# Two-block products for groups 4 and 5, z rounded in memory of its own, tile 1 finished in halves, and new splits and orders

## The edit

The x tiles and the context are joined in one input tensor (same transfers). The 8 products of the Hadamard step in each of steps 4 and 5 write 256 columns instead of 512, and VectorE crosses those two steps afterwards. Tile 0's rounded z goes to memory of its own instead of over `part`, so a round needs fewer last bits. The maximum of tile 1 is taken in two halves, and tile 1's down product goes into two banks of 256 columns. GpSimd takes a power once at the start with a dummy value. The idle products fall from 37 calls to 8. The engines' shares and orders of the weight work, of the context's blocks and of z are new, and so is the order of the steps on TensorE.

```diff
-CTX_RESTORED_BY = ("dve", "pool", "pool", "act")
-OUTPUT_BY = ("dve", "pool")
-LAST_BIT_BY = ("pool", "pool", "pool", "dve")
+CTX_RESTORED_BY = ("act", "pool", "pool", "pool")
+OUTPUT_BY = ("pool", "pool")
+LAST_BIT_BY = ("dve", "dve", "pool", "pool")
...
+SUMMED_BY = (("vector", "scalar", "scalar", "scalar", "vector"),
+             ("scalar", "scalar", "scalar", "vector", "scalar"),
+             ("scalar", "scalar", "scalar", "vector", "scalar"))
+ROUNDED_BY = (("scalar", "gpsimd", "gpsimd", "gpsimd"),
+              ("gpsimd", "gpsimd", "vector", "scalar", "scalar", "scalar", "vector", "vector"),
+              ("gpsimd", "scalar", "scalar", "scalar"))
...
-        DOWN = tuple((t, 0, D) for t in range(T))
-        Z_ORDER = [GROUPS * t + g for t in range(T) for g in (0, 2, 1, 3)]
+        DOWN = ((0, 0, D), (1, 0, D // 2), (1, D // 2, D // 2))
+        Z_ORDER = [3, 2, 1, 0, 4, 6, 5, 7]
...
+        NARROW = 6
...
-            last_bits_wait(engine, t, 2 + 2 * (g % 2))
+            last_bits_wait(engine, t, (0, 2, 1, 3).index(g) + 1)
...
+            pool.memset(pow_warm[:, 0:1], 4.0).then_inc(powers_made, 1)
+            pool.wait_ge(powers_made, 2)
+            pool.tensor_tensor(pow_warm[:, 1:2], pow_warm[:, 0:1], minus_half[:, 0:1], ALU.pow)
...
+            def maximum_half(half):
+
+                low, high = slice(512 * half, 512 * (half + 1)), slice(1024 + 512 * half, 1536 + 512 * half)
+                dve.wait_ge(mag_done, GROUPS - 1 + half)
+                if half:
+                    dve.wait_ge(am2_done, 2)
+                dve.tensor_tensor_reduce(mag[:, low], mag[:, low], mag[:, high], 1.0, am2_low if half else 0.0, ALU.add, ALU.max,
+                                         accum_out=am2[:, 1:2] if half else am2_low).then_inc(am2_done, 1)
...
-                if s < GROUPS:
+                if s < NARROW:
...
-            keep_warm(14)
             ctx_turned(0)
-            keep_warm(3)
             ctx_spread(0)
             ctx_turned(1)
+            ctx_spread(1)
             gates_spread_out()
-            keep_warm(3)
-            ctx_spread(1)
             transpose_x(0)
-            keep_warm(1)
-            transpose_x(1)
-            keep_warm(5)
-            attend(1, 0)
+            keep_warm(4)
             attend(0, 0)
             attend(0, 1)
+            transpose_x(1)
+            attend(0, 2)
+            attend(0, 3)
+            w_spread(0)
+            attend(1, 0)
             attend(1, 1)
...
             transpose_z(4)
             transpose_z(6)
             down(1, 0)
+            down(2, 0)
             transpose_z(5)
+            down(2, 1)
             down(1, 1)
             transpose_z(7)
             down(1, 2)
+            down(2, 2)
             down(1, 3)
+            down(2, 3)
```

More of the change, by code:

```diff
@@ L108, in tiles, with blocks_of @@
             return ap.rearrange("p (t n) -> p t n", t=n)
+        def blocks_of(ap):
+            return ap.rearrange("p (g n) -> p g n", g=4)
         XW = T * D
@@ L237, in output_made, with part_wait @@
             return {"dve": x1_dve, "pool": x1_pool}[engine], OUTPUT_BY[:t + 1].count(engine)
-        def part_made(t, n):
-            return (cross_done, 2 * n) if t == 0 else (pair_done, GROUPS * t + n)
+        NARROW = 6
+        def part_wait(engine, t, n):
+            crossed = min(n, 2) if t else n
+            engine.wait_ge(cross_done, 2 * GROUPS * t + 2 * crossed)
+            if n > crossed:
+                engine.wait_ge(pair_done, GROUPS * t + n)
         def last_bits_wait(engine, t, n):
@@ L254, in last_bit_made, with rounded_to @@
             t, g = turn(n)
[L255 to L257 removed]
+            last_bits_wait(engine, t, (0, 2, 1, 3).index(g) + 1)
+        def rounded_to(n):
             t, g = turn(n)
[L260 removed]
+            return z_round[t][:, g, :]
         def rounded_z(n):
[L264 removed]
+            return rounded_to(n).bitcast(I16)[:, 0:512]
         def codes_z(n):
[L268 removed]
+            return rounded_to(n).bitcast(BF16)[:, 512:1024]
         def turned_z(n):
@@ L299, in read_out @@
             if kind == "down":
-                return final_done, 2 * (n + 1)
+                return final_done, (2, 3, 4)[n]
             return kept_y(n) if n % 2 == 0 else (pair_done, n + 1)
@@ L314, in _ @@
                     sp.dma_start(quarter(raw, m, k), w[k]).then_inc(w_loaded[m][k], 16)
-            for n, (t, first, size) in enumerate(DOWN):
+            for t in range(T):
                 for half in range(2):
-                    own = slice(first + size // 2 * half, first + size // 2 * (half + 1))
-                    sp.wait_ge(final_done, 2 * n + half + 1)
+                    own = slice(D // 2 * half, D // 2 * (half + 1))
+                    sp.wait_ge(final_done, 2 * t + half + 1)
                     sp.dma_start(out[:, t, own], x_sb[:, t, own]).then_inc(out_stored, 16)
-            sp.wait_ge(out_stored, 2 * 16 * len(DOWN))
+            sp.wait_ge(out_stored, 2 * 16 * T)
         @block.gpsimd
@@ L386, in cross @@
                 before = paired.rearrange("p (a b n) -> p a b n", a=2, b=2)
-                after = part[:, 0, 1024 * (s // 2):1024 * (s // 2 + 1)].rearrange("p (a b n) -> p a b n", a=2, b=2)
+                t, g = turn(s)
+                after = part[:, t, 1024 * (g // 2):1024 * (g // 2 + 1)].rearrange("p (a b n) -> p a b n", a=2, b=2)
                 pool.wait_ge(pair_done, s + 1)
@@ L405, in round_z @@
                 last_bit_made(pool, n)
-                pool.tensor_scalar(over_part(n), z[:, t, own], sq2[:, t:t + 1], ROUND, ALU.mult, ALU.add).then_inc(zr_pool, 1)
+                pool.tensor_scalar(rounded_to(n), z[:, t, own], sq2[:, t:t + 1], ROUND, ALU.mult, ALU.add).then_inc(zr_pool, 1)
             first_rsqrt(0)
+            ctx_scaled(1)
+            x_diagonal(0)
             first_rsqrt(1)
-            x_diagonal(0)
-            x_diagonal(1)
             signed(0, 5)
-            ctx_scaled(1)
-            signed(5, 10)
             ctx_scaled(3)
             ctx_dequantised(1)
+            x_diagonal(1)
             ctx_dequantised(2)
-            w_round(0, 0)
+            ctx_dequantised(3)
+            signed(5, 10)
+            w_round(0, 1)
+            first_output(0)
+            second_rsqrt(0)
+            w_round(0, 2)
+            second_rsqrt(1)
             w_round(0, 3)
[L420 to L423, removed]
+            w_clamp(0, 3)
             w_clamp(0, 2)
-            first_output(1)
[L426 to L432, removed]
+            w_round(1, 0)
+            w_round(1, 1)
+            w_clamp(1, 7)
+            cross(1)
+            last_bit(0, 1)
+            last_bit(0, 3)
+            w_clamp(2, 1)
+            w_round(2, 0)
+            first_output(1)
+            w_clamp(2, 2)
             w_clamp(2, 3)
@@ L548, in magnitude @@
                 own = slice(512 * first, 512 * (first + n))
-                act.wait_ge(*part_made(T - 1, first + n))
+                part_wait(act, T - 1, first + n)
                 act.activation(mag[:, own], part[:, T - 1, own], ACT.Abs).then_inc(mag_done, n)
@@ L584, in _ @@
             centred(1)
+            gates_limited()
             first_squares(1)
             x_scaled(0)
+            ctx_scaled(0)
+            ctx_step(0)
             x_step(0)
[L588 to L592, removed]
             ctx_step(1)
             ctx_scaled(2)
+            ctx_step(2)
+            gates_kept()
+            ctx_dequantised(0)
+            x_scaled(1)
+            ctx_step(3)
+            x_step(1)
             keep_xT(0)
-            ctx_step(2)
+            w_abs(0, 1)
+            w_abs(0, 2)
             keep_xT(1)
-            w_abs(0, 0)
-            w_abs(0, 2)
-            ctx_step(3)
             w_abs(0, 3)
[L602 to L605, removed]
+            w_round(0, 0)
+            w_abs(1, 0)
             high_h2(0)
+            w_abs(1, 1)
             high_h2(1)
-            w_abs(1, 1)
             w_abs(1, 2)
@@ L613, in _ @@
             quant(1)
-            w_round(1, 1)
             w_round(1, 3)
+            silu(3)
+            w_round(1, 4)
+            keep_xqT(1)
             silu(0)
+            silu(2)
             silu(1)
[L618 to L622, removed]
+            w_round(1, 5)
             high_part(0)
+            silu(4)
             high_part(1)
-            w_abs(2, 0)
+            w_abs(2, 1)
+            w_abs(2, 4)
             high_part(2)
             high_part(3)
-            w_abs(2, 1)
-            silu(4)
+            w_abs(2, 2)
             keep_y(2)
-            w_abs(2, 2)
+            w_abs(2, 0)
             silu(5)
             silu(6)
-            w_abs(2, 3)
-            w_abs(2, 4)
             high_part(4)
+            w_round(2, 1)
             high_part(5)
             silu(7)
-            high_part(6)
-            w_round(2, 0)
             keep_y(4)
             w_round(2, 2)
+            high_part(6)
+            round_z(3)
+            round_z(2)
```

(149 more changed lines are left out.)

90 lines of the change are left out of this document (36 added, 54 removed).

## The program it belongs to

```python
def reference(x, ctx_2048, g_xattn, g_ffn, w_gate, w_up, w_down):
    # _L0_xattn_ref: both operands rounded to fp8 per block of 128, then einsum('emk,enk->emn')
    x = x + jnp.tanh(g_xattn[0]) * _L0_xattn_ref(_layernorm(x, axis=-1), ctx_2048)
    # h_bitlinear(x, w): x turned by a Hadamard transform along its last axis and rounded to 8 bits
    # by its row's maximum; w rounded to -1, 0, 1 by its mean magnitude; then the product
    gate = h_bitlinear(h, w_gate); up = h_bitlinear(h, w_up)      # h = _layernorm(x), 512 wide
    x = x + jnp.tanh(g_ffn[0]) * h_bitlinear(silu(gate) * up, w_down)   # 2048 wide inside
    return x                                                     # x is (4, 512, 512), float32
```

## Baseline

| what | before |
| --- | --- |
| time, median of 2 runs (range) | 95.32 us (95.09 to 95.54) |
| the profiled execution: its time, its slowest core's span | 94.47 us, 92.7 us |
| busy in that span: PE, DVE, ACT, POOL | 80.5, 70.9, 70.9, 36.6 us |
| idle products (L1097, each is two passes) | 74 instructions, 14.7 us |
| first gate product (L1179) starts | 40.08 us |
| granted TensorE clock, mean of a core | 0.802 to 0.830 |

### Its profile

How to read it: one execution, slowest core, us unless ns; L and a number is a source line. 1 busy time by engine, 2 the same in 40 slices (tenths; PEclk the granted TensorE clock), 3 DMA queues, 4 the chain that set the end, 5 groups by cost and what they waited for, 6 DMA issues and landing times.

```text
span 92.7 us, 1268 instructions; the slowest of 8 cores (91.4 to 92.7 us)
## 1 busy us (share of the span) xinstructions
PE 80.5 (87%) x376; PEld 55.8 (60%) x376; DVE 70.9 (77%) x157; ACT 70.9 (77%) x116; POOL 36.6 (40%) x58
## 2 busy tenths in 40 slices
PE   4990099999969999999999999998999999947950
PEld 4990089995425888844467976465768886413310
DVE  1036987999749996989968889999996949986430
ACT  2498959669999999789969999967796879056500
POOL 1002999808307999963040000492499000000000
PEclk9999555569988888888888888888888888888886
DMA  1989999999999999999800000000000000000303
GB/s 20 249 204 307 320 336 325 332 343 357 350 322 343 329 361 340 340 343 332 325 7 0 7 0 0 0 0 0 0 0 0 0 7 0 0 4 0 113 0 113
DMA packets 3465, 14.89 MB, mean 161 GB/s; under 512 B 386, under 2 KB 1154, under 8 KB 1922
## 3 DMA queue, kind: packets, MB, share of 16 engines
q1 hardware_dynamic: 3312, 14.75, 48.1%
q10 hardware_dynamic: 146, 0.07, 0.3%
HBM read 14.29 MB, written 0.52 MB: 160 GB/s over the span
## 4 chain that ended last, share of the span: by engine, by line
PE 61%; ACT 12%; DVE 10%; issue 8%; DMA 4%; POOL 1%; DVEq 1%; POOLq 0%
PE bank L1179 10%; PE bank L1235 9%; PE bank L1101 9%; ACT ternary L442 6%; PE bank L1097 6%; PE bank L1137 6%; PE bank L1138 6%; DMA x_sb<-x_dram 4%; PE bank L1119 4%; DVE raw L860 3%; PE bank L1130 3%; PE bank L1145 3%; PE bank L1151 2%; PE bank L1222 2%; DVE a_sb L832 2%
## 5 line engine op out<-in xcount | busy, mean ns | idle before, releaser
L442 ACT ACTIVATE ternary<-raw 128x2048 bf16<-128x2048 f32 (+1 forms) x12 | 18.5, 1546 | 0.0
L1179 PE MATMUL bank<-ternary,xqT 128*128 128x512 bf16 x64 | 18.0, 437 | 0.0
L1097 PE MATMUL bank<-ones 128*128 128x128 f32 x74 | 14.7, 362 | 1.3 <-DVE cam L665 1.3
L1097 PEld LDWEIGHTS bank<-ones 128*128 128x128 f32 x74 | 13.7, 272 | 2.0 <-DVE cam L665 1.3
L367 POOL TENSOR_SCALAR ternary<-raw,cols 128x2048 int16<-128x2048 f32 (+1 forms) x5 | 9.5, 1912 | 8.2 <-DVE cols L760 8.2
L447 ACT ACTIVATE ternary<-raw,cols 128x2048 int16<-128x2048 f32 (+1 forms) x8 | 12.3, 1576 | 0.2 <-DVE cols L760 0.2
L1137 PE MATMUL bank<-had_w,hi 128*128 128x256 f32 (+1 forms) x32 | 12.3, 398 | 0.0
L1179 PEld LDWEIGHTS bank<-ternary,xqT 128*128 128x128 bf16 x64 | 6.6, 109 | 8.2 <-issue 8.0
L1138 PE MATMUL bank<-had_w,lo 128*128 128x256 f32 (+1 forms) x32 | 11.3, 368 | 0.0
L372 POOL TENSOR_SCALAR ternary<-ternary 128x2048 bf16<-128x2048 int16 (+1 forms) x5 | 8.9, 1787 | 4.0 <-ACT ternary L447 3.9
L1235 PE MATMUL bank<-ternary,raw 128*128 128x512 bf16 x32 | 9.1, 436 | 0.0
(11 more groups left out here) (122 smaller groups left out, 152.2 us busy)
## 6 DMA issues: line engine op xcount, KB each, us to landing
raw<-w_gate_dram SPq DMA_DIRECT2D x4, 1024.0 KB, 13.3
raw<-w_up_dram SPq DMA_DIRECT2D x4, 1024.0 KB, 23.4
raw<-w_down_dram SPq DMA_DIRECT2D x4, 1024.0 KB, 31.7
ctx_sb<-ctx_t_dram SPq DMA_DIRECT2D x4, 256.0 KB, 6.4
x_sb<-x_dram SPq DMA_DIRECT2D x2, 256.0 KB, 4.1
out_dram<-x_sb SPq DMA_DIRECT2D x4, 128.0 KB, 1.9
ident<-identity_dram ACTq DMA_DIRECT2D x1, 64.0 KB, 4.0
had<-hadamard_dram SPq DMA_DIRECT2D x1, 64.0 KB, 6.8
```

The lines of the kernel that those rows point to most:

```text
L442: act.activation(share(ternary, m, i), share(raw, m, i), ACT.Abs, accum_out=wpart[:, SHARES * m + i:SHARES * m + i + 1]).then_inc(summed[" ...
L1097: pe.matmul(bank[7][:, 0:P], ones[:, :], ones[:, :], start=True, stop=True)
L1179: last = pe.matmul(dst[:, :], xqT[:, k, P * t:P * (t + 1)], ternary[:, m, at:at + D], start=(k == 0), stop=(k == KB - 1))
```

## On the chip

The changed kernel takes 87.14 us (median of 11, 86.92 to 87.41); the kernel before, run beside it, 94.38 us (median of 10). The profiled execution took 86.91 us with a span of 85.1 us.

The account below looks back on a forecast made before the run. TensorE's work was taken to set the time from the first gate product on, with a chain through the attention ahead. Gains of 2.1, 1.0, 0.5 and 1.0 us sum to 4.6; 95.3 less 4.6 gives 90.7; predicted 90.8 us, range 88.4 to 93.8.

Parts of the forecast that it names:

- The step that failed: From the first gate product at 40.08 us to the last down product, TensorE hardly pauses, so its work sets the time.
- Two-block products: Hadamard step: 16 products of 512 columns halved, mean from 466 to 330 ns, 0.13 us each, 2.1 us in all.
- Earlier codes of tile 1: Tail: halved maximum, earlier round and VectorE without the z copy cut TensorE's waits of 0.83 and 0.38 us by about 1.0 us.
- The last addition: End: with the down product in halves, one final addition of 0.48 us follows the last product instead of two, 0.5 us.
- The front: Before the gate products: GpSimd restores the last context block, removed idle products free TensorE's queue, attention may start slow; 1.0 us net.
- The risk named as the strongest: Attention's 16 passes without idle products: each about 0.4 us longer, 6.5 us, giving 97.5 us; slower by over 2% 0.09.

## Afterwards

### Why the prediction was wrong

**The main cause is TensorE's granted clock.** Of the 7.2 us, about 4 us come from the clock staying at 1.00 (2.4 GHz) where it had fallen to 0.81 near 25 us, and about 3 us from the rest of the change. The kernel before, unchanged, has cores of both levels: 92.0 us is the median span of those at 0.81 (132 cores), 88.0 us of those that kept 1.00 (50 cores), and the one execution of it in which no core fell took 91.01 us against 94.11 us in the median of its group. All 96 cores seen of the changed kernel kept 1.00, with a median span of 85.0 us. 92.0 less 88.0 is 4.0 us of clock (3.1 us by that one execution), 88.0 less 85.0 is 3.0 us of all else. In the changed kernel the level would cost more: with idle calls put back, or with steps 4 and 5 wide, its cores at 0.81 took 88.8 to 90.6 us against 84.5 to 85.6 us for the others, 4.3 to 5.6 us. That the change keeps the clock up was seen on two chips: a variant of it had 0 of 32 cores at 0.81 where the kernel before had 30 of 56 (4 idle calls more), another 2 of 32 where it had 64 of 72 (steps 4 and 5 wide).

**The step that failed** is the first: the prediction took the 0.81 of the profile as given, let TensorE's work at that level set the time from 40 us to the end, and asked of the idle products only whether the attention would start slowly. It had no term for the clock after the attention. It took the clock of 0.93 from 20 to 30 us only as a sign for the attention's start, but that is a mean: the clock was 1.00 until 26 us and 0.83 in the microsecond behind it. In place of that missing term the runs showed 4.0 us from the clock. The forecast of 90.8 us lies 3.7 us above the 87.14 us measured, and 4.0 us of that are the clock; the other errors nearly cancel: the start of 95.3 us, the median of two runs, was 0.9 us above the 94.38 us of ten, while the sum of 4.6 us was 1.4 us more than the 3.2 us (7.2 less 4.0) left for its terms. (The sum itself gives 90.7 us; 0.1 us was added without a reason.) The terms, one by one:

- **Two-block products, 2.1 us forecast: 0.6 us.** The changed kernel with steps 4 and 5 wide again took 87.84 us in the median, and its cores at full clock 85.6 instead of 85.0 us. At 1.00 TensorE isn't full between 50 and 70 us: in the kernel before with 4 idle calls a core at 1.00 has TensorE busy 18.38 of the 20 us and VectorE 19.76, and VectorE got the crossing.
- **Earlier codes of tile 1, 1.0 us forecast: 1.6 us at equal clocks.** At 0.81 the kernel before waited 0.83, 0.38 and 0.49 us behind tile 0's down product. At 1.00 the down product is shorter and the waits grow to 1.71, 0.42, 0.67 and 0.24 us, 3.04 us in all, since tile 0's down product takes 3.45 instead of 4.20 us while tile 1's first codes on VectorE and ScalarE are ready for TensorE as late behind its start as before (5.2 against 5.0 us). The changed kernel waits 0.09 and 0.56 us there and has a new wait of 0.82 us ahead of the last transposes of tile 0's z: 1.47 us, 1.6 us less. The halved maximum, the earlier round and the moved copy were not tested one by one.
- **The last addition, 0.5 us forecast: gained and lost again.** From the modelled end of the last product to the end of the additions it is 0.52 us (81.69 to 82.21) instead of 1.02 us (83.74 to 84.76, the kernel before with 4 idle calls, on a core at 1.00). But the output's transfers took 2.4 us in the median, not 1.9 us.
- **The front, 1.0 us forecast: none of its own.** The first gate product starts at 38.30 us instead of 40.08 us, but the kernel before with 4 idle calls starts it at 38.1 us on a core at 1.00 and at 40.0 us on a core at 0.81 of the same execution. That earlier start is the clock's too.
- **The risk named as the strongest, a slow attention for 6.5 us: a small part of it came.** Four of the sixteen passes took 2.75 instead of 1.8 us, the other twelve ran at the full level. With idle products added in a gap all sixteen did, and the kernel gained about 0.2 us.

**What keeps the clock up is only partly settled.** That the whole change does it is shown, which part of it is not. The idle products may have a part: put back into the changed kernel, the 20 early calls gave 12 of 40 cores at 0.81 and all 37 gave 4 of 32, against 0 of 96 in the changed kernel. But that kernel's chip is not recorded, and on the chip of those two runs a kernel with the changed one's 8 calls (steps 4 and 5 wide) had 2 of 32. They aren't all of it: the kernel before with 8 idle calls still had 46 of 48 cores at 0.81 there, and the changed kernel with 4 more calls on another chip 0 of 32. The kernel before with none ahead of the attention had 10 of 40, against its own 30 of 56 beside it. The fall comes near 25 us, so its cause is to be sought ahead of that, in the orders and splits of the context's and the attention's work; no run separates them. Two runs meant to isolate the attention's order stalled ScalarE (97.65 and 96.24 us); none of their cores fell to 0.81, but they stood still for microseconds at the front, so that says little. The kernel before itself went from 64 of 72 to 30 of 56 cores at 0.81 between chips, so small differences of these counts prove nothing.

**What the 3.0 us at equal clock are made of** is known in part: 0.6 us for the two-block products and 1.6 us for the shorter waits in the tail. The last 0.8 us, and what the new splits of the weight work and tile 0's z in memory of its own are worth, no run shows.

The Trainium skill, "TensorE: Matmul & The Clock Gate", part 1, "Seeing it yourself", describes a current limiter that sets a die to 13/16 of the clock once three of its four cores do dense products, and holds it there while the load lasts. The traces agree with the level (0.81) and the holding: it lasts to the end of the kernel. They differ on the die: one pair of cores can be at 0.81 and the other pair of the same die at 1.00, and all eight cores of the changed kernel do without it although TensorE is busy for 17.8 to 18.0 of the 20 us from 50 to 70 us. Whether this limiter is what lowers the clock here is not shown.

### What to carry to other kernels

Look at the granted clock before pricing TensorE's work: a level below 1.00 in the profile is not a constant, and a change that was made for other reasons can free it. Here that was worth more than all the rearrangements together (4 against 3 us). Where cores of one execution stand at two levels, compare their spans: that gives the price of the clock (4 us of 92) without any experiment, and shows which engine becomes full at the higher level. Try each kernel without its idle products: here 29 calls less cost nothing (93.99 against 94.44 us in the kernel before), though 4 in the right gap brought the changed kernel's first passes to the full level. And compare shares of cores at a level only on one chip.

### What the runs showed of the hardware that was not expected

- The 0.81 level comes and goes from execution to execution of one kernel, by pairs of neighbouring cores, and its share differs from chip to chip (64 of 72, 38 of 56 and 30 of 56 cores of the kernel before): in one execution of the changed kernel with the early idle calls cores 2 and 3 had means of 0.82 and spans of 88.8 us, while cores 0, 1, 6 and 7 had 0.94 to 0.96 and 84.3 to 84.6 us.
- The recorded clock can be wrong ahead of its first change. In the changed kernel the row reads 1.00 from the start, but the eight transposes from 16.77 us follow each other in 0.234 us (until 18.64), as in the kernel before at the recorded 0.50 (0.239 us), and the eight from 23.17 us in 0.111 us (until 24.06). The spacing of equal instructions tells the true level:

```profile
16.77 2.08 PE L1142 MATMUL bank<-ternary,stage 128*128 128x128 f32 x8 [2.27 <-DVE stage L731]
18.64 1.92 PE L1120 MATMUL bank<-ones 128*128 128x128 f32 x8
...
23.17 1.05 PE L1142 MATMUL bank<-ternary,stage 128*128 128x128 f32 x8
24.06 2.23 PE L1153 MATMUL bank<-ctx_sb,stage 128*128 128x512 f32 x4
```

- A clock of 0.93 to 0.98 in the mean and a slower kernel go together when one engine's fixed list stalls: with tile 1's transposes put behind tile 0's first attention passes, ScalarE, whose next copy reads them, lost 6.75 us in one wait.
